# RWKV mixing of the first two batches moved into the preceding expert layer's stage, with the setup of RWKV's stage reordered

**Profile.** The page is one execution under the profiler, slowest core; times in us unless marked ns, Lnnn a source line. Parts: engine busy times, 40 slices in busy tenths (PEclk is TensorE's granted clock), DMA queues, the critical chain, the costliest instruction groups (busy, mean ns, idle before and its releaser), DMA issues. The chain is left out here.

```text
span 653.2 us, 9452 instructions
## 1 busy us (share of the span) xinstructions
PE 481.2 (74%) x2826; PEld 307.7 (47%) x2835; DVE 450.7 (69%) x1165; ACT 279.4 (43%) x358; POOL 215.2 (33%) x202
## 2 busy tenths in 40 slices
PE   6778877876668996776778777685396876999820
PEld 3423444343326554323333433342386876899820
DVE  2758787675585664499999999999854732444346
ACT  2677777673211221566873683755321211112100
POOL 1620020202172102154435437637516361223221
PEclk9859999798697998698998899998599887999975
DMA  6587535000410000600000000004015455667642
GB/s 196 173 247 185 122 87 126 1 1 1 156 53 0 2 1 1 170 1 0 1 2 0 0 2 24 8 2 144 30 57 144 136 169 173 206 205 237 198 139 69
DMA packets 38566, 56.63 MB, mean 87 GB/s; under 512 B 6877, under 2 KB 27229, under 8 KB 38501
## 3 DMA queue, kind: packets, MB, share of 16 engines
q1 hardware_dynamic: 36244, 51.34, 27.6%
q0 software_dynamic: 2272, 4.69, 2.0%
HBM read 45.56 MB, written 11.52 MB: 87 GB/s over the span
## 5 line engine op out<-in xcount | busy, mean ns | idle before, releaser
L1302 PE MATMUL sc<-xe,w_now 128*128 128x128 f32 x624 | 82.7, 289 | 5.5 <-DVE xe L1696 3.9
L1302 PEld LDWEIGHTS sc<-xe,w_now 128*128 128x128 f32 x624 | 78.0, 203 | 7.7 <-DVE xe L1696 4.7
L285 POOL TENSOR_TENSOR rstd<-var_e,m_half 128x4 f32<-128x4 f32 x12 | 13.6, 1136 | 171.9 <-DVE var_e L267 171.8
L1430 ACT ACTIVATE sil<-sc 128x512 f32<-128x512 f32 x39 | 23.3, 597 | 108.3 <-PE sc L1302 105.3
L1195 POOL DMA_INDIRECT y_rows<-y_out,place x39 | 37.4, 958 | 96.9 <-DVE y_out L1719 95.7
L1143 POOL TENSOR_TENSOR num<-sum_ev,prods 128x512 f32<-128x512 f32 x32 | 40.5, 1266 | 79.6 <-issue 32.4
L1696 DVE TENSOR_SCALAR xe<-sc,dom 128x128 f32<-128x128 f32 x39 | 13.7, 351 | 69.8 <-PE sc L1291 67.5
L1248 PE MATMUL tail<-lent,num 128*128 128x128 f32 x256 | 38.8, 302 | 21.1 <-DVE num L1486 13.9
L480 PE MATMUL sc<-q_st,k_st 72*128 72x512 bf16 (+3 forms) x256 | 48.4, 324 | 5.9 <-DMA k_st<-k_split 4.8
L1235 PE MATMUL sc<-mix_v,lent 128*128 128x512 f32 x64 | 36.8, 659 | 20.1 <-DVE prods L1468 19.7
L1248 PEld LDWEIGHTS tail<-lent,num 128*128 128x128 f32 x256 | 34.8, 209 | 29.9 <-DVE num L1486 19.4
(11 more groups left out here) (235 smaller groups left out, 1015.3 us busy)
## 6 DMA issues: line engine op xcount, KB each, us to landing
w_now<-in_w SPq DMA_DIRECT2D x39, 512.0 KB, 4.0
k_st<-k_split SPq DMA_DIRECT2D x32, 96.0 KB
x_in<-x_sorted SPq DMA_DIRECT2D x39, 65.0 KB, 2.3
q_st<-q_split SPq DMA_DIRECT2D x16, 144.0 KB
w_all<-in_w SPq DMA_DIRECT2D x8, 256.0 KB, 5.3
num<-y_rows SPq DMA_DIRECT2D x8, 256.0 KB, 4.8
q_split<-part SPq DMA_DIRECT2D x4, 384.0 KB, 3.6
k_split<-part SPq DMA_DIRECT2D x4, 384.0 KB, 4.2
```

Source lines behind the costliest of these rows:

```text
L1302: ins = pe.matmul(to[:, f * P:(f + 1) * P], w_now[w][:, lo + f * P:lo + (f + 1) * P], xe[u][:, :], start=True, stop=True)
```

**Timings so far.**

- time, median of 3: 654.62 us (651.2 to 655.79)
- profiled execution: 655.06 us, span 653.2 us

**Reference program.**

```python
# layer 0: attention, layernorm, mixture of experts (8 routed and 2 shared experts, 64 wide), layernorm -> x
# layer 1: RWKV time mixing, then routed experts
def _time_interp(x, eps):
    Tn = x.shape[1]
    curr = jnp.pad(x, ((0, 0), (1, 0), (0, 0)))[:, :Tn]
    prev = jnp.pad(x, ((0, 0), (0, 1), (0, 0)))[:, 1:]
    return eps * curr + (1.0 - eps) * prev
R = (_time_interp(x, EPS_R) @ Wr.T + br).reshape(n, t, H, HS)
K = (_time_interp(x, EPS_K) @ Wk.T + bk).reshape(n, t, H, HS)
V = (_time_interp(x, EPS_V) @ Wv.T + bv).reshape(n, t, H, HS)
e = jnp.exp(jnp.clip(W + K, -20.0, 10.0))            # W: decay times distance to the end
past_attention = jnp.cumsum(e * V, axis=1)
past_energy = jnp.cumsum(e, axis=1)
eu = jnp.exp(jnp.clip(U.reshape(1, 1, H, HS) + K, -20.0, 10.0))
WKV = (shift(past_attention) + eu * V) / (shift(past_energy) + eu)
out = (jax.nn.sigmoid(R) * WKV).reshape(n, t, -1) @ Wo.T + bo
```

**Change tried.** The two tiles of each mixed input are allocated for the whole kernel, and six scratch tiles of attention now lie on them. The mixing of batches 0 and 1 is issued in the first expert layer's stage: ScalarE scales batch b-1 at the end of its loop over batch b (b = 1, 2), and VectorE does the multiply-add of batch b-2 at the end of its loop over batch b (b = 2, 3). There is one set of scaled tiles, so the scaling of batch 1 waits for the multiply-add of batch 0. In RWKV's stage TensorE no longer waits for the routing constants and for the halved weights ahead of its first product; those waits moved to where the counts and the output product need them. ScalarE halves the output weights after tile 2, and VectorE prepares the routing constants after the sums of tile 1. Batches 2 and 3 are mixed as before.

```diff
--- before.py
+++ after.py
@@ -152,9 +152,12 @@
         bo = lent[:, 4 * CH:4 * CH + S].rearrange("p (t d) -> p t d", t=TB)
         lead = sb("lead", [P, CH], BF16)
         times = sb("times", [P, 2, S], BF16)
+        mix = [{q: sb(f"mix_{q}{u}", [P, S]) for q in "kvr"} for u in range(2)]
         g_w = sb("g_w", [P, E8])
         dom = sb("dom", [P, E8])
 
+        SOON = 2
 
         early = top.enter_context(ExitStack())
         x_feat = sb("x_feat", [P, B * S], ctx=early)
@@ -291,6 +294,20 @@
                     nc.gpsimd.tensor_tensor(x_tok[:, b * TB:(b + 1) * TB, :], xn[:, :, :], bo[:, :, :], ALU.add)\
                         .then_inc(tok_stored[n], 1)
 
+        def scale_on_scalar(act, scaled, b):
+
+            if b:
+                act.wait_ge(mixed, 3 * b)
+            for q in "krv":
+                nc.scalar.mul(scaled[q][:, :], x_pad[:, b, 2:S + 2], 1.0 - MIX[q]).then_inc(scaled_ready, 1)
+
+        def mix_on_vector(dve, scaled, b):
+
+            for k, q in enumerate("krv"):
+                dve.wait_ge(scaled_ready, 3 * b + k + 1)
+                nc.vector.scalar_tensor_tensor(mix[b % 2][q][:, :], x_pad[:, b, 0:S], MIX[q], scaled[q][:, :],
+                                               ALU.mult, ALU.add).then_inc(mixed, 1)
+
         def turn_norm_on_tensor(pe, n, b, use):
 
             pe.wait_ge(xn_ready[n], b + 1)
@@ -312,13 +329,13 @@
             f_v = sb("f_v", [P, P], ctx=one)
             f_ra = sb("f_ra", [P, P], ctx=one)
             f_rb = sb("f_rb", [P, P], ctx=one)
-            cos = sb("cos", [P, S], ctx=one)
-            sin = sb("sin", [P, S], ctx=one)
+            cos = mix[0]["k"]
+            sin = mix[0]["v"]
             tri_max = sb("tri_max", [P, 2, 2 * P], ctx=one)
-            ra = sb("ra", [P, S], ctx=one)
-            rb = sb("rb", [P, S], ctx=one)
-            rot = sb("rot", [P, S], ctx=one)
-            res = [sb(f"res{k}", [P, S], ctx=one) for k in range(3)]
+            ra = mix[0]["r"]
+            rb = mix[1]["k"]
+            rot = mix[1]["v"]
+            res = [mix[1]["r"]] + [sb(f"res{k}", [P, S], ctx=one) for k in range(1, 3)]
             part = [[sb(f"part{u}{k}", [P, 3, S], BF16, ctx=one) for k in range(3)] for u in range(2)]
 
 
@@ -708,6 +725,7 @@
             lead_in = sb("lead_in", [P, CH], ctx=two)
             lead_mid = sb("lead_mid", [P, CH], BF16, ctx=two)
             row_kind = sb("row_kind", [P, 2], ctx=two)
+            scaled = {q: sb(f"scaled_early_{q}", [P, S], ctx=two) for q in "kvr"}
             h1, h3, gb = (bank[0], bank[1]), (bank[2], bank[3]), (bank[4], bank[5])
 
 
@@ -853,6 +871,9 @@
                         softmax_part(b + 1)
                     if b:
                         keep_features(b - 1)
+                        if b - 1 < SOON:
+                            act.wait_ge(tail_read[2], b * TAIL_USES[2])
+                            scale_on_scalar(act, scaled, b - 1)
                 keep_features(B - 1)
 
             @block.vector
@@ -949,6 +970,9 @@
                     hidden(b, 4)
                     if b + 1 < B:
                         weigh(b + 1)
+                    if b >= 2 and b - 2 < SOON:
+                        dve.wait_ge(tail_read[2], (b - 1) * TAIL_USES[2])
+                        mix_on_vector(dve, scaled, b - 2)
                 residual_on_vector(dve, 2, B - 1, 0)
                 norm_on_vector(dve, 2, B - 1, norms[B - 1])
                 norms[B - 1].close()
@@ -995,7 +1019,6 @@
         slot = sb("slot", [P, 2, TB], U32)
         with ExitStack() as three:
             NTILE = B * CT
-            mix = [{q: sb(f"mix_{q}{u}", [P, S], ctx=three) for q in "kvr"} for u in range(2)]
             scaled = {q: sb(f"scaled_{q}", [P, S], ctx=three) for q in "kvr"}
             ubk = sb("ubk", [P, CT], ctx=three)
             brh = sb("brh", [P, CT], ctx=three)
@@ -1242,6 +1265,7 @@
                 def output(n):
                     b, c = n // CT, n % CT
                     if c == 0:
+                        pe.wait_ge(half_ready, 1)
                         pe.wait_ge(tail_read[3], b)
                     pe.wait_ge(y_ready, n + 1)
                     for t in range(TB):
@@ -1266,15 +1290,13 @@
                 def counts(b):
 
                     pe.wait_ge(chosen_ready, b + 1)
+                    pe.wait_ge(ld_ids, 6 * 16)
                     picks = chosen[:, :, :].rearrange("p t e -> p (t e)")
                     n = TB * E8
                     pe.matmul(pv[:, n:2 * n], before_tri[:, :], picks, start=True, stop=True)
                     pe.matmul(pv[:, 2 * n:3 * n], one_row[:, :], picks, start=True, stop=True).then_inc(counts_ready, 1)
 
                 pe.wait_ge(ld_gate, 2 * 16)
-                pe.wait_ge(ld_ids, 6 * 16)
-
-                pe.wait_ge(half_ready, 1)
                 for n in range(NTILE):
                     project(n)
                     if n >= CT:
@@ -1349,13 +1371,6 @@
             def _(act):
                 act.wait_ge(setup, 2)
 
-                def scale(b):
-
-                    if b:
-                        act.wait_ge(mixed, 3 * b)
-                    for q in "krv":
-                        nc.scalar.mul(scaled[q][:, :], x_pad[:, b, 2:S + 2], 1.0 - MIX[q]).then_inc(scaled_ready, 1)
-
                 def tile(n):
                     w, c = n % 2, n % CT
                     act.wait_ge(k_ready, n + 1)
@@ -1401,13 +1416,13 @@
                     for k in range(2):
                         nc.scalar.copy(x_row[k][:, :, 0:D], x_tok[:, b * TB:(b + 1) * TB, :]).then_inc(row_copied, 1)
 
-                scale(0)
-                nc.scalar.mul(w_half[:, :, :], w_out[:, :, :], 0.5).then_inc(half_ready, 1)
                 for n in range(NTILE):
                     tile(n)
+                    if n == 2:
+                        nc.scalar.mul(w_half[:, :, :], w_out[:, :, :], 0.5).then_inc(half_ready, 1)
                     b = batch_at(n, SCALE_AT)
-                    if b is not None:
-                        scale(b)
+                    if b is not None and b >= SOON:
+                        scale_on_scalar(act, scaled, b)
                     if n % HALF == 1 and n > HALF:
                         k = n // HALF - 1
                         logs(k)
@@ -1446,12 +1461,8 @@
             def _(dve):
                 def interpolate(b):
 
-                    if b >= 2:
-                        dve.wait_ge(v_ready, (b - 1) * CT)
-                    for k, q in enumerate("krv"):
-                        dve.wait_ge(scaled_ready, 3 * b + k + 1)
-                        nc.vector.scalar_tensor_tensor(mix[b % 2][q][:, :], x_pad[:, b, 0:S], MIX[q], scaled[q][:, :],
-                                                       ALU.mult, ALU.add).then_inc(mixed, 1)
+                    dve.wait_ge(v_ready, (b - 1) * CT)
+                    mix_on_vector(dve, scaled, b)
 
                 def sums(n):
                     w, e = n % 2, e_wu[n % EDEEP]
@@ -1622,23 +1633,24 @@
                 for w in range(2):
                     nc.vector.memset(sum_e[w][:, 0:1], 0.0).then_inc(setup, 1)
                     nc.vector.memset(sum_ev[w][:, 0:1], 0.0).then_inc(setup, 1)
-                interpolate(0)
-                dve.wait_ge(ld_ids, 6 * 16)
-                nc.vector.memset(one_row[:, :], 1.0).then_inc(setup, 1)
-                nc.vector.tensor_copy(start[:, 0, :], region[:, 0:E8]).then_inc(setup, 1)
-                nc.vector.memset(cnt[:, E8:E8 + 1], 0.0).then_inc(setup, 1)
-                nc.vector.memset(used[:, :], 0.0).then_inc(setup, 1)
-                nc.vector.memset(tiles_to[:, 0:1], 0.0).then_inc(setup, 1)
-                dve.wait_ge(setup, 12)
+                dve.wait_ge(setup, 7)
                 sorting = [sorting_steps(b) for b in range(B)]
                 for n in range(NTILE):
                     sums(n)
+                    if n == 1:
+                        dve.wait_ge(ld_ids, 6 * 16)
+                        nc.vector.memset(one_row[:, :], 1.0).then_inc(setup, 1)
+                        nc.vector.tensor_copy(start[:, 0, :], region[:, 0:E8]).then_inc(setup, 1)
+                        nc.vector.memset(cnt[:, E8:E8 + 1], 0.0).then_inc(setup, 1)
+                        nc.vector.memset(used[:, :], 0.0).then_inc(setup, 1)
+                        nc.vector.memset(tiles_to[:, 0:1], 0.0).then_inc(setup, 1)
+                        dve.wait_ge(setup, 12)
                     if n:
                         gate_sum(n - 1)
                     if n >= LAG:
                         divide(n - LAG)
                     b = batch_at(n, MIX_AT)
-                    if b is not None:
+                    if b is not None and b >= SOON:
                         interpolate(b)
                     b = batch_at(n, RESIDUAL_AT)
                     if b is not None:
```

**After the run.** Faster: a run takes 1.0% less time than it did.

The changed kernel takes 648.31 us (median of 9 runs, 646.68 to 651.24), the kernel before 655.79 us beside it (9 runs, 651.2 to 659.48). The ratio is 0.9898, with an interval from 0.9875 to 0.9921: 6.7 us less (5.2 to 8.2). This ratio is the recorded comparison of all runs; the two medians alone would give 7.5 us. Timed a second time, in another job, the same kernel took 647.76 us against 653.91, ratio 0.9896 (0.9877 to 0.9914), 6.8 us less.

The account below looks back on a forecast made before the run. VectorE was taken to bound the kernel from RWKV's first clip up to the second expert layer. The terms 3.9 + 1.8 - 0.4 - 0.2 = 5.1 us took 654.6 to 649.5 us, range 646.3 to 652.8.

Parts of the forecast that it names:

- The start: Opening of RWKV's stage: TensorE's first k product begins at about 262.0 us instead of 265.98, gaining 3.9 us.
- The table load: Start of RWKV's stage: ScalarE's table load of 1.28 us hides behind TensorE's first k product.
- The chain from the first product to the first clip: Start of RWKV's stage: from TensorE's first product to VectorE's first clip takes the same 6.70 us as before.
- The loop: RWKV's tiles: batch 1's mixing leaves VectorE's queue, 1.8 us gained; setup operations put about 0.4 us back.
- The setup behind tile 1: RWKV's loop on VectorE: small setup operations moved behind tile 1 put about 0.4 us back.
- The first expert layer: First expert layer: moved multiply-adds of 1.9 us each fit VectorE's 5.08 us idle times; 0.2 us charged as loss.
- The chain from VectorE's mixing through ScalarE's scaling to the gates: First expert layer: silus and gate copy come 3 to 4 us later, near 240.4, just before the down product ends at 240.7.
- The second expert layer: Second expert layer: follows on what RWKV leaves and shifts whole, 654.6 - 5.1 = 649.5 us.
- the clock in that layer: Second expert layer: granted clock falls from 0.88 to 0.83, TensorE's work grows 7.5 us, giving 657.0 us; slower had chance 0.04.
- a change within 1%: Whole kernel: time within 1% of before, chance 0.65, against 0.31 for faster by over 1% and 0.04 for slower.

**Why the prediction was right, and where it was not.**

The main cause of the measured outcome is that RWKV's first tile reaches VectorE 3.7 us sooner. VectorE bounds the kernel from there on (198.73 us busy of 208), and its queue became 1.5 us shorter from its first operation on RWKV's first tile, a clip, to the clip of the last tile. Both were traced twice: opening of the stage to first clip 10.76 and 10.66 us before, 7.06 and 7.00 after; first to last clip 188.75 and 188.76 before, 187.26 and 187.32 after. That is 5.2 us of 6.7 (5.2 to 8.2).

- **The start, forecast at 3.9 us, measured at 3.7.** TensorE's first product moved from 4.06 to 0.15 us behind the opening, as said. It takes both halves of the change. With the mixing alone moved, and the waits and the setup left where they were, the load of the last routing constant held TensorE for 5.04 us, and the first clip came 10.74 us behind the opening, as before. With the waits and the setup alone moved it came at 7.82 us, since TensorE waited for the first mixed input until 1.79 us.
- **The table load, forecast to hide behind the k product, hid behind the r and v products.** It ran only when the k product was done, at 265.48 us in the trace, after 2.63 us of idle ScalarE, and put the first exponential 3.42 us behind the product's start, where it was 2.09 before. It cost nothing all the same: the exponential that the first clip needs still waited 1.43 us for TensorE (1.42 before). The load takes 1.28 us. The Trainium skill, "ScalarE activation tables: per-element evaluation and per-set limits", What a function is on this engine, has two functions of different sets one table load of 1283 ns apart, and the trace agrees.
- **The chain from the first product to the first clip, forecast at the same 6.70 us, took 6.91 and 6.85.** It follows TensorE's clock, which was at the lower level when the product began and rose on the way: the granted clock over the first 8 us behind the product's start was 0.64 and 0.65 here and 0.67 and 0.68 before (6.70 and 6.60 us). With the waits and the setup alone moved it was 0.75, and the chain took 6.03 us. So the start gave 0.2 us less than forecast.
- **The loop, forecast at 1.8 less 0.4 us, measured at 1.5.** Without batch 1's mixing the clips of tiles 4 and 5 are 4.81 us apart instead of 6.62. With batch 0 alone mixed early they are 6.62 us apart again and the loop takes 189.12 us instead of 187.26, so nothing hid this work in RWKV's stage. The setup behind tile 1 costs 0.38 us (4.79 to 5.17 us between the clips of tiles 1 and 2).
- **The first expert layer, forecast at 0.2 us lost, lost nothing.** From its first to its fourth residual sum it takes 50.23 or 50.24 us in all eight traces, those of both kernels and of the four variants. The chain from VectorE's mixing through ScalarE's scaling to the gates, forecast to end near 240.4 us against 240.7, did end 0.59 us before its product (241.69 against 242.28): all of the moved work fits into VectorE's wait for the down product, which fell from 5.08 to 0.92 us.
- **The second expert layer, said to shift whole, did not: this is the step that failed.** The forecast kept its length, and 5.1 us for the sum. Its tiles take 147.60 and 147.72 us before, and 146.09 and 144.54 after: 1.5 to 3.2 us that the sum did not have. What the traces show behind it is TensorE's clock. The 16 up products of tile 10 take 3.65 us at a granted clock of 0.53 before, and 2.05 us at 1.00 after, behind the same wait of 2.1 us; the distance from tile 7 to tile 8 is 0.7 us shorter as well. This reaches the end of the layer, since the loads of tile 13 and, in the same queue, of tile 14 wait for an output that TensorE makes behind these products: up to tile 14 the changed kernel gains 2.0 to 2.7 us. The 24 tiles behind it vary by 1.6 us between its own two traces, so what they add or take is not put down to the change. All four traces without the gain (both of before, tiles' places alone changed, batch 0 alone mixed early) have the up products at 3.65 to 3.68 us and the layer at 147.3 to 147.7 us; all four with it have them at 2.05 us and the layer at 144.3 to 146.1 us. With the 2.0 to 2.7 us the sum comes to 7.2 to 7.9 us, inside the intervals of both timings (6.7 us, 5.2 to 8.2, and 6.8 us, 5.6 to 8.0); without them 5.2 us lies at the edge of the first and outside the second.

The forecast had named the clock in that layer as what could turn the result round, by a fall from 0.88 to 0.83. It moved the other way, 0.88 to 0.89 over the stretch, and it matters where in the stretch.

Why the clock is full at tile 10 in one kernel and half in another is not settled. How early the tile comes does not decide it: it starts at 522.62 us at the full clock with the mixing alone moved, and at 522.41 us at the half clock with batch 0 alone mixed early. Nor does the wait in front of it, which is 2.1 us in all eight traces. The gain is easily lost: in the one trace with batch 0 alone mixed early it is gone, though that kernel differs from the changed one only in where batch 1 is mixed, outside this layer.

At another place the clock differs between two executions of one program. Just ahead of the opening of RWKV's stage four transpositions on TensorE take 1.11 us at a granted clock of 0.50 in one trace of the kernel before and 0.66 us at 0.91 in the other, and 0.66 us at 1.00 and 1.12 us at 0.50 in the two of the changed one; the last residual sum to the opening takes 6.56 and 6.16, and 6.15 and 6.57 us. The Trainium skill, "TensorE: Matmul & The Clock Gate", What's actually happening, says that the number of matmuls that one kernel runs at the lower clock, and how long they take, can vary from run to run, and these traces agree. For tile 10, though, both executions of each kernel agree, 3.65 and 3.68 us before and 2.05 us twice after; two traces of each do not exclude chance.

Two thirds of the probability stood on a change within 1%, and the measured 1.02% lies just on the other side of that bound, which both intervals straddle. With the clock's part left out the gain would have been 0.8%, as forecast. The time forecast, 649.5 us, came near the measured 648.31 in part by luck: it started from 654.6 us, the median of three runs, and from the 655.79 us measured beside the change the same sum gives 650.7.

**What to carry to other kernels.**

Where one engine bounds a stage, look at what the first link of its chain waits for: six small loads that TensorE needs only for the counts, after tile 20, held its first product for 4 us, and only together with ready inputs was taking that wait away worth its full length. Work that prepares a stage is free in the stage before if it fits into a wait of the same engine; lay the moved chain, with its waits across engines, beside the end of that wait. And add up two traces stretch by stretch from fixed marks: stretches that repeat to 0.1 us carry the cause, and in one that doesn't, look for a product whose duration changed with the granted clock, and then for the wait through which it reaches the end.

**What the runs showed of the hardware.**

- A block of up products behind the same 2.1 us of idle TensorE runs at a granted clock of 0.51 to 0.53 in four traces and of 1.00 in four others, and each of the two kernels traced twice kept its level. Half the clock cost 1.6 us of 3.65 for 16 products, and 2.3 us together with tile 7.
- With the scaling in RWKV's stage, ahead of ScalarE's wait for the first product, the table load began right behind the last scaling, while the product was still running (264.32 us, product from 264.14 to 265.97). With no operation of ScalarE in the stage ahead of that wait, the load came when the product was done (265.48 us). What sets this was not tried.
- From the same first product to the same first clip it took 6.03 to 6.96 us in the eight traces, in the order in which TensorE's clock came back: the longest goes with a granted clock of 0.64 over the first 8 us, the shortest with 0.75.
